# A fused attention and quantised-FFN layer on eight cores: tail, streamed weight slots, first tiles and mask order rearranged

## The diff under test

- First tiles: ScalarE normalises tiles 5, 6 and 7 each one place ahead of the eviction of the tile before it; VectorE's statistics of tile 7 and the eviction of tile 7's first half move up one place.
- Attention steps: VectorE takes the mask and maximum of unit s (v_unit_begin) ahead of the scaling of unit s-1 (v_unit_end) and of the bank evictions.
- Streamed forms: in pass 0's down stage the WF slots rotate over eight places to the end; before, the second half of the stage rotated over four. The token forms of pass 1, which lie in the four freed places, were made during the second product of that half (1, 6, 3) and late in its last product (7, 4); now 6, 3, 7, 4 are made during the last product and 1 during the first hidden block of pass 1. The load of WGU for block 46 waits for the sixth product instead of the seventh.
- Tail: the residuals of two column blocks are loaded into RX in one go and added by VectorE rather than GpSimd; the statistics, normalisation and stores of token tiles 8 to 11 move ahead of the last product; for tiles 12 to 14 VectorE adds, scales and adds the residual in one sequence, and GpSimd prepares tile 15 alone. Each of the eight tiles has its own mv, rstd and nmr.

The diff, without the declarations of the eight mv, rstd, nmr, the semaphore names and the index argument of v_stats and g_rstd:

```diff
@@ -161,7 +161,7 @@
...
 XST_OF = {8: 0, 9: 1, 10: 2, 11: 3, 12: 0, 13: 2, 14: 3, 15: 2}
-XF_ORDER = ((6, 7, 3, 4, 1), (1, 6, 3, 7, 4))
+XF_ORDER = ((6, 7, 3, 4, 1), (6, 3, 7, 4, 1))
 WF_AT = {2: 0, 3: 1, 4: 2, 5: 3, 6: 4, 7: 5, 1: 6}
...
@@ -171,9 +171,7 @@
...
         return [(120, 124, 128, 132, 136, 140, 184)[m % 7] for m in range(84)]
-    wide = (120, 124, 136, 140, 88, 92, 96, 100)
-    return ([128, 132, 184, 188] + [wide[m % 8] for m in range(38)]
-            + [(120, 124, 136, 140)[m % 4] for m in range(42)])
+    return [128, 132, 184, 188] + [(88, 92, 136, 140, 120, 124, 96, 100)[m % 8] for m in range(4, 84)]
...
 def h_slots(p):
@@ -285,8 +283,9 @@
...
     YT = [sb("YT%d" % i, 56 + 8 * i, D, F32) for i in range(8)]
+    RX = [sb("RX%d" % i, 148 + 4 * i, 512, F32) for i in range(8)]
     RB = [sb("RB%d" % i, (204, 188, 190)[i], 512, F32) for i in range(3)]
-    M6S = [sb("M6S%d" % i, (120, 122)[i], 512, F32) for i in range(2)]
+    M6S = sb("M6S", 120, 512, F32)
     RL = [sb("RL%d" % i, (144, 182, 146, 180)[i], 512, F32) for i in range(4)]
...
@@ -957,10 +956,12 @@
...
             v.wait_ge(S["xq_ld"].h, S["xq_ld"].of((1, 1)))
-            v.wait_ge(dn_done.h, dn_done.of(("h", 0, 0, 6, 10)))
+            v.wait_ge(dn_done.h, dn_done.of(("h", 0, 1, 6, 3)))
         if i == 7 and p == 1:
...
             v.wait_ge(mg_t.h, mg_t.of((0, 3)))
+        if i == 1 and p == 1:
+            v.wait_ge(dn_done.h, dn_done.of(("h", 0, 1, 6, 7)))
         if i == 1 and p == 0:
...
@@ -1025,8 +1026,8 @@
...
                 v_weight_sum(v, n, 2)
-                if p == 0 and hb == 0:
-                    v_token_form(v, 0, 1)
+                if hb == 0:
+                    v_token_form(v, p, 1)
                 v_weight_sum(v, n, 1)
...
@@ -1220,8 +1221,6 @@
...
                         v_ystats(v, 0, 3, gg - 4)
-                    if k == 1 and ep == 1 and p == 0 and gg in (2, 5, 8):
-                        v_token_form(v, 1, (1, 6, 3)[gg // 3])
                     if k == 2 and gg < 4:
...
@@ -1233,7 +1232,14 @@
...
                             v_h_sum(v, p, 1, 6, gg)
-                    if k == 5:
+                    if k == 5 and p == 1 and ep == 1:
+                        if gg < 4:
+                            v_ystats(v, 1, 0, gg)
+                        elif gg < 8:
+                            v_mult(v, 1, 1, 1, gg - 4)
+                            v_residual(v, 1, gg - 4)
+                            v_stats(v, None, gg - 4, ("y", 1, 1, gg - 4), st=bst3[:, (gg - 4) * 24:(gg - 3) * 24])
+                    elif k == 5:
                         if 4 <= gg < 8:
...
@@ -1243,9 +1249,8 @@
...
                             v_ystats(v, ep, 1, gg - 7)
-                        if p == 0 and ep == 1 and gg == 8:
-                            v_token_form(v, 1, 7)
-                            v_token_form(v, 1, 4)
+                        if p == 0 and ep == 1 and 5 <= gg < 9:
+                            v_token_form(v, 1, XF_ORDER[1][gg - 5])
                         if p == 0 and ep == 1 and gg == 10:
...
@@ -1257,44 +1262,46 @@
...
-    def v_residual(v, ti):
...
-        n = 24 + ti
-        v.wait_ge(S["rb_ld%d" % (n % 3)].h, S["rb_ld%d" % (n % 3)].of(n))
-        v.wait_ge(md_done.h, md_done.of((1, 1, 2, ti)))
-        x = acc(1, 1, 2, ti)
-        yt_add_v.inc(v.tensor_tensor(x, x, RB[n % 3][:, :], ALU.add), ("b2", ti))
+    def v_residual(v, b, ti):
...
+        row, e = ti + 4 * (b == 2), 1 + 2 * (b == 1)
+        v.wait_ge(S["rx_ld%d" % b].h, S["rx_ld%d" % b].of(3))
+        v.wait_ge(md_done.h, md_done.of((1, 1, b, ti)))
+        x = acc(1, 1, b, ti)
+        yt_add_v.inc(v.tensor_tensor(x, x, RX[4 * (b - 1) + ti][:, :], ALU.add), (b, ti))
+        v.wait_ge(yt_add_v.h, yt_add_v.of((b, ti)))
+        bn_done.inc(v.bn_stats(bst3[:, row * 24 + e * 6:row * 24 + e * 6 + 6], x), ("y", 1, b, ti))
...
     def v_final(v, ti):
...
         yq = acc(1, 1, 3, ti)
+        bank = B[SETS[(7 + 6) % 2][ti]][:, :]
         v.wait_ge(dn_done.h, dn_done.of(("pd", 1, 1, 6, ti)))
-        m6 = M6S[ti % 2][:, :]
-        if ti >= 2:
-            v.wait_ge(yt_add_v.h, yt_add_v.of(("b3", ti - 2)))
-        md_done.inc(v.tensor_tensor(m6, B[SETS[(7 + 6) % 2][ti]][:, :], SD[1][3][:, :], ALU.mult), ("m6", ti))
-        v.wait_ge(md_done.h, md_done.of(("m6", ti)))
-        v.wait_ge(yt_add.h, yt_add.of(("t", ti)))
-        yt_add_v.inc(v.tensor_tensor(yq, yq, m6, ALU.add), ("b3", ti))
-        v.wait_ge(yt_add_v.h, yt_add_v.of(("b3", ti)))
+        if ti < 3:
+            v.wait_ge(t2_done.h, t2_done.of((1, 1, ti)))
+            o4_done.inc(v.tensor_tensor(yq, bank, yq, ALU.add), (1, 1, ti))
+            v_mult(v, 1, 1, 3, ti)
+            v.wait_ge(md_done.h, md_done.of((1, 1, 3, ti)))
+            v.wait_ge(S["rl_ld"].h, S["rl_ld"].of(3))
+            yt_add_v.inc(v.tensor_tensor(yq, yq, RL[ti][:, :], ALU.add), (3, ti))
+        else:
+            md_done.inc(v.tensor_tensor(M6S[:, :], bank, SD[1][3][:, :], ALU.mult), "m6")
+            v.wait_ge(md_done.h, md_done.of("m6"))
+            v.wait_ge(yt_add.h, yt_add.of("t"))
+            yt_add_v.inc(v.tensor_tensor(yq, yq, M6S[:, :], ALU.add), (3, ti))
+        v.wait_ge(yt_add_v.h, yt_add_v.of((3, ti)))
         bn_done.inc(v.bn_stats(bst3[:, row * 24 + 18:row * 24 + 24], yq), ("z", ti))
-        v_stats(v, None, ti, ("z", ti), st=bst3[:, row * 24:(row + 1) * 24])
+        v_stats(v, None, ti, ("z", ti), st=bst3[:, row * 24:(row + 1) * 24], m=4 + ti)
...
     def v_last(v):
         for ti in range(4):
-            v_ystats(v, 1, 1, ti)
-            v_stats(v, None, ti, ("y", 1, 1, ti), st=bst3[:, ti * 24:(ti + 1) * 24])
+            v_mult(v, 1, 1, 2, ti)
+            v_residual(v, 2, ti)
         for ti in range(4):
-            v_mult(v, 1, 1, 2, ti)
-            v_residual(v, ti)
-            v.wait_ge(yt_add_v.h, yt_add_v.of(("b2", ti)))
-            bn_done.inc(v.bn_stats(bst3[:, (4 + ti) * 24 + 6:(4 + ti) * 24 + 12], acc(1, 1, 2, ti)), ("y", 1, 2, ti))
-        for ti in range(4):
-            v.wait_ge(ln3_s.h, ln3_s.of(("r", ti)))
             v_final(v, ti)
         v.wait_ge(rs_done.h, rs_done.of(("z", 3)))
-        ln3_v.inc(v.tensor_scalar(YT[7][:, 0:1024], YT[7][:, 0:1024], mv[3][:, 0:1], rstd[3][:, :],
+        ln3_v.inc(v.tensor_scalar(YT[7][:, 0:1024], YT[7][:, 0:1024], mv[7][:, 0:1], rstd[7][:, :],
                                   ALU.subtract, ALU.mult), ("z", 3))
...
@@ -1315,13 +1322,13 @@
...
         v_x_stats(v, 6)
+        v_x_stats(v, 7)
         v_tile(v, 5)
-        v_x_stats(v, 7)
         v_evict(v, ("k", 0, 0))
...
         v_x_stats(v, 8)
+        v_tile(v, 7)
         v_evict(v, ("v", 0, 4))
-        v_tile(v, 7)
         v_x_stats(v, 9)
...
@@ -1342,12 +1349,12 @@
...
         for s in range(len(STEPS)):
+            v_unit_begin(v, s)
             v_unit_end(v, s)
...
                         v_evict(v, ch)
-            v_unit_begin(v, s)
             for tt in range(NT):
...
@@ -1385,13 +1392,13 @@
...
         s_evict(a, ("v", 0, 3))
+        s_norm(a, 5)
         s_tile(a, 4)
-        s_norm(a, 5)
+        s_norm(a, 6)
         s_evict(a, ("q", 0, 0))
         s_tile(a, 5)
-        s_norm(a, 6)
+        s_norm(a, 7)
         s_tile(a, 6)
-        s_norm(a, 7)
         s_tile(a, 7)
...
@@ -1464,14 +1471,10 @@
...
         for ti in range(4):
-            a.wait_ge(rs_done.h, rs_done.of(("y", 1, 1, ti)))
-            ln3_s.inc(a.activation(YT[ti][:, :], YT[ti][:, :], AF.Identity, scale=rstd[ti][:, :],
-                                   bias=nmr[ti][:, :]), ("r", ti))
-        for ti in range(4):
             a.wait_ge(rs_done.h, rs_done.of(("z", ti)))
...
             ln3_s.inc(a.activation(YT[4 + ti][:, lo:2048], YT[4 + ti][:, lo:2048], AF.Identity,
-                                   scale=rstd[ti][:, :], bias=nmr[ti][:, :]), ("z", ti))
+                                   scale=rstd[4 + ti][:, :], bias=nmr[4 + ti][:, :]), ("z", ti))
...
     def s_down(a, p):
...
@@ -1498,6 +1501,11 @@
...
                 o2c_done.inc(a.activation(acc(p, ep, 1, ti), bank[4][ti][:, :], AF.Copy), (p, ep, ti))
+            if p == 1 and ep == 1:
+                for ti in range(4):
+                    a.wait_ge(rs_done.h, rs_done.of(("y", 1, 1, ti)))
+                    ln3_s.inc(a.activation(YT[ti][:, :], YT[ti][:, :], AF.Identity, scale=rstd[ti][:, :],
+                                           bias=nmr[ti][:, :]), ("r", ti))
             for ti in range(4):
...
@@ -1589,7 +1598,7 @@
...
         elif n == NHB + 2:
-            g.wait_ge(dn_done.h, dn_done.of(("h", 0, 1, 6, 10)))
+            g.wait_ge(dn_done.h, dn_done.of(("h", 0, 1, 5, 10)))
         else:
...
@@ -1620,15 +1629,22 @@
...
+    def g_rx(g, b):
...
+        for ti in range(4):
+            e, row = 1 + 2 * (b == 1), 8 + ti + 4 * (b == 2)
+            S["rx_ld%d" % b].inc(g.dma_start(out=RX[4 * (b - 1) + ti][:, :],
```

(62 more changed lines are left out.)

## The computation

```python
# x: (8, 2048, 2048); one batch entry per core
xn = layernorm(x)
Q, K, V = proj(Wq), proj(Wk), proj(Wv)      # on 16 global tokens + xn, 16 heads of 128
scores = Q @ K.T * 128 ** -0.5 + mask       # band of 256 keys and 16 global tokens
attn = softmax(scores)
x = layernorm(x + (attn @ V) @ Wo.T + x)
gate = silu((x @ (wq_gate - 128).T) * s_gate)   # wq_*: int32 values 0..255, HID = 5632
up = (x @ (wq_up - 128).T) * s_up
down = ((gate * up) @ (wq_down - 128).T) * s_down
x = layernorm(x + down)
```

## Where the time went without the edit

| what | value |
|---|---|
| time before, 3 runs | median 2821.85 us (2800.73 to 2948.57) |
| profiled execution, its own time | 2801.66 us |
| span of the profiled execution, slowest core (core 1) | 2799.7 us |
| spans of the 8 cores | 2789.0 to 2799.7 us |
| TensorE busy with matmuls | 2690.5 us, 96% |
| VectorE, ScalarE, GpSimd busy | 1707.2, 817.0, 304.6 us |
| TensorE's share of the chain that ended last | 85% |

### Profiler output for the unedited kernel

How to read it: one execution, slowest core, us unless ns; L and a number is a source line. 1 busy time by engine, 2 the same in 40 slices (tenths; PEclk the granted TensorE clock), 3 DMA queues, 4 the chain that set the end, 5 groups by cost and what they waited for, 6 DMA issues and landing times.

```text
span 2799.7 us, 44606 instructions; the slowest of 8 cores (2789.0 to 2799.7 us)
## 1 busy us (share of the span) xinstructions
PE 2690.5 (96%) x13553; PEld 1260.8 (45%) x13553; DVE 1707.2 (61%) x3391; ACT 817.0 (29%) x1615; POOL 304.6 (11%) x457
## 2 busy tenths in 40 slices
PE   5899999999998999999999999998999999999995
PEld 2444444454443444444444444443444444444442
DVE  5556666676555646666666663554676667754846
ACT  5445555555444222222222221100122222211012
POOL 1100000000000001100000000313200000000516
PEclk9999999999999999999999999999999999999998
DMA  9367886686353446644444446768756655555656
GB/s 245 68 110 158 165 181 144 144 181 143 86 99 75 159 168 213 165 85 89 91 89 83 86 91 221 179 161 178 129 118 134 133 119 114 119 143 155 207 154 221
DMA packets 129586, 392.20 MB, mean 140 GB/s; under 512 B 10448, under 2 KB 65616, under 8 KB 106448
## 3 DMA queue, kind: packets, MB, share of 16 engines
q0 software_dynamic: 31504, 166.21, 34.9%
q1 hardware_dynamic: 97856, 223.14, 24.4%
HBM read 444.36 MB, written 94.37 MB: 192 GB/s over the span
## 4 chain that ended last, share of the span: by engine, by line
PE 85%; DVE 4%; DMA 4%; issue 3%; ACT 2%; POOL 2%; DVEq 0%; ACTq 0%; POOLq 0%; SPq 0%
PE bank L540 37%; PE bank L685 17%; PE bank L438 11%; PE bank L475 8%; PE bank L456 7%; PE bank L575 1%; PE bank L614 1%; ACT P L1452 1%; DMA WF<-wfsp 1%; DVE nmax L1126 1%; DVE bst L775 1%; DMA WV<-wv 1%; DMA wfsp<-WR 1%; DMA WGU<-wgu 1%; POOL YT L1666 1%
## 5 line engine op out<-in xcount | busy, mean ns | idle before, releaser
L540 PE MATMUL bank<-XS,WS 128*128 128x512 bf16 x2112 | 498.6, 379 | 1.8 <-ACT SVC L1535 1.8
L438 PE MATMUL bank<-xnT,WQK 128*128 128x512 bf16 x2048 | 473.7, 380 | 0.0
L685 PE MATMUL bank<-WF,HF 128*128 128x512 bf16 x1584 | 343.9, 379 | 0.8 <-DVE HF L1151 0.8
L540 PE MATMUL bank<-XQ,WS 128*128 128x512 bf16 x1408 | 333.9, 380 | 6.5 <-DVE bank L982 6.5
L540 PE MATMUL bank<-XQ,WGU 128*128 128x512 bf16 x1408 | 332.4, 379 | 0.0
L540 PEld LDWEIGHTS bank<-XS,WS 128*128 128x128 bf16 x2112 | 206.3, 98 | 251.4 <-issue 3.3
L438 PEld LDWEIGHTS bank<-xnT,WQK 128*128 128x128 bf16 x2048 | 198.5, 98 | 212.6 <-issue 2.7
L946 DVE TENSOR_TENSOR WS<-WGU 128x1024 bf16<-128x1024 bf16 x440 | 288.4, 689 | 4.6 <-PE bank L685 4.4
L989 DVE TENSOR_TENSOR TC<-bank,SVC 128x512 f32<-128x512 f32 x88 | 60.9, 692 | 319.0 <-ACT SVC L1535 319.0
L456 PE MATMUL bank<-WV,xnT 128*128 128x512 bf16 x1024 | 243.0, 389 | 7.7 <-DMA WV<-wv 5.6
L685 PEld LDWEIGHTS bank<-WF,HF 128*128 128x128 bf16 x1584 | 154.7, 98 | 188.3 <-issue 2.1
(11 more groups left out here) (149 smaller groups left out, 3002.7 us busy)
## 6 DMA issues: line engine op xcount, KB each, us to landing
WGU<-wgu POOLq DMA_DIRECT2D x88, 1024.0 KB, 8.2
WF<-wfsp SPq DMA_DIRECT2D x140, 512.0 KB, 4.5
WR<-wd POOLq DMA_DIRECT2D x44, 512.0 KB, 7.1
wfsp<-WR SPq DMA_DIRECT2D x44, 512.0 KB, 4.7
wfsp<-WX SPq DMA_DIRECT2D x44, 384.0 KB, 6.4
XB<-x SPq DMA_DIRECT2D x16, 1024.0 KB, 9.9
WQK<-wqk POOLq DMA_DIRECT2D x16, 1024.0 KB, 12.8
XO<-x SPq DMA_DIRECT2D x16, 1024.0 KB, 5.1
```

What stands on the lines that cost most here:

```text
L438: ins = t.matmul(bank[:, :], w, xnT[:, m * T + b * 512:m * T + (b + 1) * 512], start=start, stop=stop)
L540: ins = t.matmul(bank[:, :], w[:, m * 128:(m + 1) * 128], xv[:, :, m * 128:(m + 1) * 128], start=fresh and m == 0, stop=m == 7, skip_group ...
L685: ins = t.matmul(B[banks[ti]][:, :], h_form(p, ep, k, gg, jj, ti), WF[p][kib][:, j * 512:(j + 1) * 512], start=fresh and gg == 0 and jj == ...
```

## Timing with the edit

Change in run time: +0.61%.

The changed kernel took 2821.84 us (median of 20 executions, fastest 2814.77), the kernel before 2802.26 us (median of 20, fastest 2799.8). The ratio is 1.0061, 95% interval 1.0046 to 1.0077: slower by 0.6%, some 17 us.

A forecast was written before the change was run, and what follows sets the result against it. The prediction took TensorE to bound the kernel, matmuls filling 96% of the span; tail 10, streamed forms 7, first tiles 4 and attention 1 us sum to 22 us off 2801, about 2779 us, range 2764 to 2800.

The forecast's parts named there:

- The step that failed: Attention steps: VectorE has slack in most steps and waits on its products are small (5.9 us); 1 us off.
- The named way to the other side: Attention: the mask first delays scaling, 0.2 us at 256 units, 51 us less 21 us elsewhere: 2831 us, slower by 1%.
- The tail: After the last matmul: normalisation of earlier tiles leaves the end, VectorE bounds and ends near 2779; 10 us off.
- the final sequence: Tail: VectorE's last sequence, from 2775.96 in the kernel before, would run from about 2756 and end near 2779.
- The streamed forms: Pass 0's down stage: eight slots remove TensorE's 10.8 us WF wait; new wait takes half back; net 7 us off.
- a new wait: After pass 0: four forms, centring and a weight form follow a store; TensorE waits 5 us or more.
- The first tiles: Kernel start: TensorE waits 26.2 us for normalised tiles; the three that move cost about 1.8 us each; 4 us off.
- the 21 us forecast: Gain forecast for the parts other than attention: tail 10 us, streamed forms 7 us, first tiles 4 us.

## Afterwards

### Why the prediction was wrong

The forecast was 2779 us, 22 us less than 2801; measured were 2821.84 us against 2802.26, a ratio of 1.0061 (1.0046 to 1.0077). The sign was wrong.

**The main cause.** VectorE's new order in the attention steps: mask and maximum of the new unit ahead of the scaling of the older one and of the bank evictions. TensorE makes the new unit's score product in the same step, and mask and maximum need it. Put into the kernel before by itself it made the time 1.0102 of before (1.0072 to 1.0131); taken out of the changed kernel it left 0.9974 (0.9962 to 0.9985). Between that and the changed kernel's 1.0061 lie 0.87%, or 24 us. All other parts of the change together gained 7 us.

**The step that failed: "VectorE has slack in most steps, and the waits on its products are small", priced at 1 us gained.** VectorE has slack on average (in the kernel before 488.52 us busy in the 795 us from 120 to 915), but what counts is when a product is ready. VectorE takes its instructions in order, so a mask that needs this step's score product holds back everything behind it, also what was ready long ago. Two chains pass through that. The scaled probabilities: PT, the masked and transposed probabilities of four units that TensorE needs next, started 1.87 us after the score product instead of 0.34 us (medians of 64), and heads 0 to 14 grew from 735.3 to 749.1 us, mostly by tenths of a microsecond in some steps. The growth is uneven (core 0): the six heads with the least projection work in them, 42 to 46 us long, grew by 9.5 us together, the nine others, of 50 to 57 us, by 5.4. With evictions first and only scaling and PT behind the mask that stage took 749.6 us, so its loss comes from these. The evictions: with both behind the mask, an output bank complete at 935.94 us was evicted at 944.09, after the next score product, mask and scaling, and TensorE waited 1.93 us for it; head 15's units and the output projection grew from 256.3 to 266.5 us. With the evictions first this stage took 256.1 us. With the evictions alone behind the mask the kernel was as fast as before, ratio 0.9991 (0.9978 to 1.0005): 4.7 us lost in the output stage, won back in heads 12 to 14. The prediction read one row of waits of the old order, 5.9 us for PT, as a measure of the new order. Even in the old order TensorE's waits for VectorE's results in the attention were 11.5 us (PT 5.9, PG 3.2, Y 2.4), and they say only how that order did.

The in-order rule is also what the Trainium skill states, on the page "TensorE: Matmul & The Clock Gate", section "Architectural detail: the array is 16× 32×32, not 1× 128×128": the queues of ScalarE and VectorE are strict first in, first out. The trace agrees, with the eviction at 944.09 that stood behind a 3.79 us wait for a score product.

**The named way to the other side.** The forecast did name a mask that delays the scaling, at 0.2 us for each of 256 units, 51 us, or 2831 us in all, but left that outside its range of 2764 to 2800 us. The mechanism is half of the truth. Its size was 14 us, as only some steps grew, and the second half, evictions that wait for a product they do not need, was not named.

**The tail, forecast 10 us.** The time after the last matmul fell from 27.6 to 22.5 us, but the down stage before it grew from 247.5 to 250.7 us, so 2 us are left. With the old mask order put back it is the same: 22.1 and 250.0 us. That the final sequence would start earlier was right, and two things were missed. The residual additions, moved from GpSimd to VectorE, stood for their loads with the hidden sums behind them, and TensorE waited 4.1 us for those sums in all, against 0.8 us before (core 1). And four normalisations on ScalarE were put ahead of the evictions of the sixth product's banks, which started at 2782.85 though the product had ended at about 2778.7. VectorE was forecast to end its last statistics some 7 us after the last matmul; they ended at 2810.96, 13.3 us after it (before: 15.7 us).

**The streamed forms, forecast 7 us.** TensorE's wait for WF fell from 10.8 to 2.5 us, and a new wait appeared where the four forms, the centring and a weight form come after a store, as the prediction said; it was 13.7 us on core 1 and 6.3 us on core 3, against a forecast of 5 us or more. The stage from pass 0's first down product to pass 1's first gate product fell from 279.0 to 275.7 us in the changed kernel and to 273.9 us in that with the old mask order: 3 to 5 us in the median core. In three other runs that leave this stage as it was it took 278.6 to 281.8 us. On core 1, the slowest of the profiled execution, it did not fall but grew, from 280.4 to 282.5 us, so there the new wait took back all that the streamed forms had won.

**The first tiles, forecast 4 us.** The first score product came 2.9 us earlier (153.5 to 150.6). That term held. On core 1 four waits for a tile, of 1.8 to 1.9 us each and 7.3 in all, fell to 2.3 us in all, and a later one grew from 0.4 to 2.0.

So the change less its mask order is worth 7.3 us in the time of the slowest core, not the 21 us forecast, and the mask order costs 24.

### What to carry to other kernels

On an engine that runs in order, ask of each instruction that is moved forward what it waits for and what then stands behind it. Work that is ready, above all an eviction that frees a bank and the last link before the bottleneck engine's next input, goes ahead of work that needs a product of the same step. Small waits in one order are no bound for the waits of another order, busy shares say nothing about either, and delays of a few tenths of a microsecond can be missing from a list of waits: compare the starts of stages and heads. Two changes of order that each cost little may cost much together (in the output stage nothing for late scaling, 4.7 us for late evictions, 10.8 us for both), so price an order as a whole, and price each part of a mixed change by itself: here a 24 us loss hid a 7 us gain.

### What the runs showed of the hardware

Adds on GpSimd can be held up by VectorE. In the changed kernel's tail (core 1) two of them in a row take 2.50 us, 1.25 us each, but the one at 2741.33, beside a close run of two-input operations on VectorE, takes 9.40 us:

```profile
2741.33 9.40 POOL L1682 TENSOR_TENSOR YT<-YT,RB 128x512 f32<-128x512 f32 x1 [62.68 <-DVE YT L1206]
...
2748.92 0.68 DVE L1152 TENSOR_TENSOR HF<-HA 128x1024 bf16<-128x1024 bf16 x1
...
2751.84 2.50 POOL L1682 TENSOR_TENSOR YT<-YT,RB 128x512 f32<-128x512 f32 x2
```

It ends at 2750.7, after the last of VectorE's run (2748.92 + 0.68 = 2749.6). The change did not bring this: in each of the six kernels profiled here, one such add, of 9.39 or 9.40 us, stands on three to six of the eight cores. The Trainium skill, page "SBUF — State Buffer", section "SBUF: two separate sides", says that the two engines share a port pair under an exclusive lock, held for a whole instruction; a VectorE instruction with two inputs in the on-chip memory takes it against a GpSimd one that reads there. The trace agrees that one holds the other up, and shows that a run of short VectorE instructions can hold GpSimd up for 8 us.

A load that comes late can cost TensorE several microseconds by way of ScalarE. The kernel before, core 1, head 4:

```profile
388.51 2.00 ACT L1511 ACTIVATE WR<-WR,nzp 128x2048 bf16<-128x2048 bf16 x1 [4.80 <-DMA WR<-wd]
...
390.42 0.47 ACT L1452 ACTIVATE P<-bank,nmax 128x272 bf16<-128x272 f32 x1
...
392.20 0.22 PE L586 MATMUL bank<-cb,Pn 128*128 128x128 bf16 x1 [2.48 <-DVE PG L1102]
```

ScalarE waited 4.80 us for the load of WR, with the next unit's exponential queued behind the centring of WR; TensorE then waited 2.48 us for the probabilities, and its granted clock, 1.00 in the 4 us up to 392, was 0.50, the lower of its two levels, from 393 to 396. The head took 50.9 us where core 4 took 46.3, so the wait is about half of what was lost. Three cores of the kernel before have such a longer attention (739.0 to 741.1 us against 734.1 to 736.2 in the others), all by a longer head 4 (50.9 to 53.3 us), so part of the difference between cores within one execution may be of this kind; the cause was read on core 1 only.
